# Other start addresses for n2T, nxT and the parts of wv in a graph transformer layer

## The diff under test

Only the allocation changes. The two parts of wv move behind all other weights, 64 bytes further on, and four paddings grow or appear. The table gives the byte of 256 at which a tile begins, with the size of every tile rounded up to 32 bytes; offsets inside the tiles are multiples of 512 bytes.

| product | held / moving tile | before | after | moving less held |
|---|---|---|---|---|
| q, k | wq, wk / nxT | 0 / 224 | 0 / 32 | 224, then 32 |
| v | nxT / wv | 224 / 0 | 32 / 64 | 32, then 32 |
| output | oT / wo | 224 / 0 | 224 / 0 | 32, then 32 |
| first MLP product | w1 / n2T | 0 / 160 | 0 / 32 | 160, then 32 |
| second MLP product | h_hi, h_lo / w2 | 224 / 0 | 224 / 0 | 32, then 32 |
| transpose of n2 | n2 / ident | 128 / 192 | 128 / 0 | 64, then 128 |

```diff
-        hi = {n: sb(f"{n}_hi", list(t.shape), F32R) for n, t in raw.items()}
-        lo = {n: sb(f"{n}_lo", list(t.shape), F32R) for n, t in raw.items()}
+        hi = {n: sb(f"{n}_hi", list(t.shape), F32R) for n, t in raw.items() if n != "wv"}
+        lo = {n: sb(f"{n}_lo", list(t.shape), F32R) for n, t in raw.items() if n != "wv"}
+
+        sb("phase_wv", [P, 16])
+        hi["wv"], lo["wv"] = (sb(f"wv_{part}", [P, DC, D], F32R) for part in ("hi", "lo"))
...
-        sb("phase_oT", [P, 16])
+        sb("phase_oT", [P, 64])
         oT_hi = sb("oT_hi", [P, GG, DC, P], F32R)
...
-        sb("phase_n2T", [P, 8])
+        sb("phase_n2T", [P, 40])
         n2T_hi = sb("n2T_hi", [P, DC, T], F32R)
         n2T_lo = sb("n2T_lo", [P, DC, T], F32R)
-        sb("phase_h", [P, 16])
+        sb("phase_h", [P, 48])
         h = sb("h", [P, 2, 2, T])
```

## What the kernel has to compute

```python
nx = _ln(x, ln1_g, ln1_b)
q, k, v = nx @ wq + bq, nx @ wk + bk, nx @ wv + bv      # split into 8 heads of 32
bias = jnp.where(adj > 0, 0.1 * adj * adj, -jnp.inf)
scores = jnp.einsum('bhqd,bhkd->bhqk', q, k) / np.sqrt(32) + bias
out = jnp.einsum('bhqk,bhkd->bhqd', softmax(scores), v)
x1 = x + (out @ wo + bo)
n2 = _ln(x1, ln2_g, ln2_b)
return x1 + gelu(n2 @ w1 + b1) @ w2 + b2                # w1: 256 x 1024, w2: 1024 x 256
```

## Baseline

| what | value |
|---|---|
| median of 3 runs | 726.17 us (725.74 to 726.75) |
| profiled execution, its own time | 726.38 us |
| its span | 724.6 us |
| granted TensorE clock | 0.999 |
| PE (TensorE matmul) busy | 716.2 us, 99% |
| DVE (VectorE) busy | 604.9 us, 83% |
| ACT (ScalarE) busy | 487.7 us, 67% |
| POOL (GpSimd) busy | 283.3 us, 39% |
| chain that ended last | PE 93%, DVE 3%, DMA 2% |

### Its profile

The page is one execution under the profiler, slowest core; times in us unless marked ns, Lnnn a source line. Parts: engine busy times, 40 slices in busy tenths (PEclk is TensorE's granted clock), DMA queues, the critical chain, the costliest instruction groups (busy, mean ns, idle before and its releaser), DMA issues.

```text
span 724.6 us, 22087 instructions
## 1 busy us (share of the span) xinstructions
PE 716.2 (99%) x7500; PEld 699.4 (97%) x7500; DVE 604.9 (83%) x2161; ACT 487.7 (67%) x1575; POOL 283.3 (39%) x328
## 2 busy tenths in 40 slices
PE   9899999999999999999999999999999999999998
PEld 8889999999999999999999999999999999999997
DVE  4999888898787988878898787988878888877874
ACT  3686757776576776657776576776667776667731
POOL 1354444324444233444324444233443324443310
PEclk9999999999999999999999999999999999999999
DMA  8101111101111110111101111110111101110000
GB/s 289 40 23 39 53 52 53 39 26 36 51 51 51 36 36 29 51 51 51 36 23 43 51 51 51 32 41 29 51 51 51 32 21 50 37 38 31 18 15 30
DMA packets 37539, 33.23 MB, mean 46 GB/s; under 512 B 2304, under 2 KB 37120, under 8 KB 37504
## 3 DMA queue, kind: packets, MB, share of 16 engines
q1 hardware_dynamic: 36416, 31.74, 14.0%
q10 hardware_dynamic: 1088, 1.05, 0.4%
HBM read 24.39 MB, written 8.39 MB: 45 GB/s over the span
## 4 chain that ended last, share of the span: by engine, by line
PE 93%; DVE 3%; DMA 2%; issue 1%; POOL 1%; ACT 0%; SPq 0%; DVEq 0%; POOLq 0%; ACTq 0%
PE step L160 30%; PE mlp L165 25%; PE att L363 7%; PE mix L160 6%; PE mix L165 6%; PE att L165 6%; PE att L354 5%; PE mix L374 4%; PE step L390 3%; PE step L328 2%; DMA x_in<-in_x_dram 1%; DVE sneg L795 1%; DMA cols_in<-in_vec_cols_dram 1%; POOL prob L266 0%; DVE st L749 0%
## 5 line engine op out<-in xcount | busy, mean ns | idle before, releaser
L266 POOL TENSOR_TENSOR prob<-prob,rinv 128x512 f32<-128x512 f32 x128 | 130.4, 1040 | 372.8 <-DVE rinv L802 372.8
L648 ACT ACTIVATE prob<-sneg,mneg 128x128 f32<-128x128 f32 x512 | 198.3, 390 | 3.4 <-DVE mneg L795 1.9
L165 PE MATMUL mlp<-w_lo,h_hi 128*128 128x256 f32 x512 | 145.9, 285 | 0.0
L165 PE MATMUL mlp<-w_hi,h_lo 128*128 128x256 f32 x512 | 143.2, 280 | 0.0
L165 PE MATMUL mlp<-w_hi,h_hi 128*128 128x256 f32 x512 | 142.8, 279 | 0.0
L640 ACT ACTIVATE h<-step,bias_col 128x256 f32<-128x256 f32 x192 | 78.9, 472 | 81.2 <-DVE h_lo L744 44.9
L795 DVE CUSTOM_DVE_ANT_0 sneg<-att,edge_bias 128x128 f32<-128x128 f32 x512 | 114.6, 285 | 0.3 <-issue 0.2
L160 PE MATMUL step<-n2T_hi,w_lo 128*128 128x256 f32 x384 | 110.4, 287 | 0.0
L744 DVE TENSOR_TENSOR h_lo<-h,h_hi 128x512 fp32r<-128x512 f32 x128 | 99.5, 778 | 12.8
L160 PE MATMUL step<-n2T_hi,w_hi 128*128 128x256 f32 x384 | 107.9, 281 | 0.0
L160 PE MATMUL step<-n2T_lo,w_hi 128*128 128x256 f32 x384 | 107.6, 280 | 0.0
(11 more groups left out here) (115 smaller groups left out, 1890.9 us busy)
## 6 DMA issues: line engine op xcount, KB each, us to landing
x_in<-in_x_dram SPq DMA_DIRECT2D x32, 256.0 KB, 2.7
x_res<-in_x_dram SPq DMA_DIRECT2D x32, 256.0 KB, 2.7
out_dram<-y SPq DMA_DIRECT2D x32, 256.0 KB, 2.2
adj_in<-in_adj_dram SPq DMA_DIRECT2D x32, 128.0 KB, 2.5
w_raw<-in_L_gnn_w_dram SPq DMA_DIRECT2D x2, 1024.0 KB, 11.1
wq_raw<-in_L_gnn_wq_dram ACTq DMA_DIRECT2D x1, 256.0 KB, 4.1
wk_raw<-in_L_gnn_wk_dram ACTq DMA_DIRECT2D x1, 256.0 KB, 4.4
wv_raw<-in_L_gnn_wv_dram ACTq DMA_DIRECT2D x1, 256.0 KB, 5.6
```

Source lines behind the costliest of these rows:

```text
L165: mm = nc.tensor.matmul(psum, l, r[:, k, :], start=first and t == 0, stop=last and t == 2, skip_group_check=skip)
L266: pool.tensor_tensor(prob[:, j, heads, :], prob[:, j, heads, :], rinv[:, j, heads].unsqueeze(2).to_broadcast([P, 4, P]), ALU.mult).then_in ...
L648: e = act.activation(prob[:, j, hh, :], sneg[:, j, hh, :], ACT.Exp, bias=mneg[:, j, hh:hh + 1], scale=-1.0, accum_out=lsum[:, j, hh:hh + 1])
```

## A guess before measuring

TensorE was taken to bound the kernel, its chain filling each slot of about 21.8 us. Savings of 0.07 to 0.11 us over 32 slots give 2.2 to 3.5 us, shaded to 2.2: 724.0 us, range 721.8 to 727.4.

## On the chip

New time over old: 0.9978, so close to no change.

The change made the kernel faster by a small, real amount: 724.86 us median of 11 runs (724.0 to 725.99) against 726.39 us before, a ratio of 0.9978 with a 95% interval of 0.9970 to 0.9986. That is 1.5 us less (1.0 to 2.2 us by the interval).

The account below looks back on a forecast made before the run.

Parts of the forecast that it names:

- The doubt: The gap between products may partly be line 160's operand order rather than the address; sum shaded to 2.2 us.
- q and k were to gain 0.04 us a slot: 24 matmuls of q and k, distance 224 to 32: 2.84 us before, a slot saves 0.04 us if distance is the cause.
- 36 matmuls of the first MLP product: First MLP product, distance 160 to 32: these 36 matmuls save 0.02 to 0.03 us a slot.
- The 12 matmuls of that product behind the transposes: Last 12 of the first MLP product, 1.44 us before: save 0.01 to 0.04 us a slot from the distance.
- the silent one: v, output and second MLP product, at distance 32 before and after, served as the comparison; no cost was counted for them.
- Its own sum: Savings on q, k and the first MLP product: 0.07 to 0.11 us a slot, 2.2 to 3.5 us over 32 slots.
- The transposes of n2: Small transposes, distance 64 to 128, 0.58 us for four; nothing counted for their new distance.
- The strongest way to a slower time: Distance 32 is bad for line 160: 72 matmuls a slot take 1 ns more each, 2.3 us, so 728.5 us.

## Looking back

### Why the prediction came out right, and what it missed

The kernel is 1.5 us faster because the q and k projections and the first MLP product issue their matmuls closer together when the moving operand starts 32 bytes of 256 above the held one: q and k went from 118.3 to 116.7 ns a matmul. The chain of waits of a steady slot holds nothing but TensorE, so each nanosecond between two of its starts counts. A slot fell from 21.793 to 21.733 us, and about 31 such slots give 1.9 us. The forecast was 724.0 us, 2.2 us under the time before; the measured 724.86 us, 1.5 us under (ratio 0.9978, 0.9970 to 0.9986), lies in its range.

- The forecast read the pace from three groups of products in the trace of before: 2.80 us for 24 matmuls at distance 32, 2.82 at 160 and 2.84 at 224. It took the distance for the cause, with a doubt that the order of operands might be (line 160, of q, k and the first MLP product, holds the weights and moves the activations). The doubt fell. With the held weights moved and the activations at their old bytes, q and k took 2794 ns for 24 matmuls, where they had taken 2839, and the slot 21.707 us. With the first MLP product put at 224 and q and k at 160, the former took the 2.84 us, and the very sequence of intervals, that q and k had had at 224, and the kernel was slower than before (727.6 against 726.4 us). Not all of it followed the distance: q and k at 160 took 2.86 us, not the 2.82 that the other product had had there, so a distance can have more than one pace.
- q and k were to gain 0.04 us a slot and gained 0.038. The run that moved only nxT and wv shows it to the nanosecond (2839 to 2801 ns), and the run that moved only n2T shows none of it.
- 36 matmuls of the first MLP product were to gain 0.02 to 0.03 us and gained 0.014, since settling into the new pace costs something (with the weights moved instead, it began in that pace and gained 0.03): after the change the first intervals of the block are 125, 116, 118, 116, 118, 118 ns before they reach the mean of 116.7.
- The 12 matmuls of that product behind the transposes were to gain 0.01 to 0.04 us and gained 0.026. The size was right and the reason wrong. With nxT and wv moved alone they gained 0.030 us although their own distance stayed at 160, and in the run that put the output projection at v's bytes they gained another 0.013 us. Before, the block ran at the slower of two paces that were seen at distance 160 (intervals of 122, 120, 116, 117 and 119 ns); with nxT and wv alone moved it ran at the faster (115, 118, 117, 120, 117). What picks the pace lies in the layout, and no run isolated it.
- The step that failed is the silent one: that products already at 32 before and after cost nothing. The output projection rose by 0.011 us, v by 0.0075 and the 12 matmuls behind v by 0.0075, 0.026 us together of the 0.078 us gained on q, k and the first MLP product; the other blocks gave 0.008 us. Over 31 slots the 0.026 us are 0.8 us. The extra lies at the edges of the blocks and not in their pace: v began with 120 and 113 ns before and with 122 and 118 after, and ran at 116.7 ns behind them in both. The distance of these blocks had not changed, but their surroundings had: before, all three stood on the same two bytes (held 224, moving 0, modulo 256), and the change put v alone on 32 and 64. With the output projection moved to these two as well, and v left where it was, the three fell by 7, 5 and 5 ns. So what v pays depends on the blocks around it, and not on its own bytes alone. That the bytes must be equal is not shown: in the two runs that put q, k and the first MLP product at 160 and 224, or at 64 and 0, v also stood at bytes of its own behind an output projection at the old ones, and took 1403 ns, within 1 ns of the 1402 with both alike. The output projection's 0.011 us came back (1412 ns) in the run that moved the weights and left its bytes and those of v alone, so a part of it hangs on q ahead of it, and which part stays open.
- That the forecast came near is in part luck. Its own sum was 2.2 to 3.5 us; it took the lowest value for the doubt about the order of operands, which proved empty, and this stood in for the extra that it had left out. The slots give 1.9 us, and the measured 1.5 us agrees with that within its interval of 1.0 to 2.2 us.
- The transposes of n2, whose distance went from 64 to 128, were to change nothing: 411 ns for four before and after.
- The strongest way to a slower time, that 32 is bad for line 160, is refuted by every run that had it there.

The Trainium skill, page "TensorE: Matmul & The Clock Gate", section "Step-by-step: what each phase is for", says that TensorE reads the moving and the held operand through two independent SBUF ports, so that loading the next weights takes no bandwidth from the running matmul; page "SBUF — State Buffer", section "SBUF: two separate sides", says that on the engine side only the port pair shared by VectorE and GpSimd causes contention, and that "PE, ACT, and DVE's dedicated pair never wait on anyone". Read that way, every distance would cost the same. The traces disagree, by a small amount: 116.7 ns per matmul at a distance of 32 and 120 ns at 0, and the measurement decides. That the two reads are what meets is the natural reading, but only the effect of their relative address is shown.

### What to carry to other kernels

Where TensorE is saturated with pairs of weight load and matmul, the start addresses of its two operands are worth about 3% of the matmul time between the best and the worst of the five distances run here (116.7 and 120.0 ns): compare start-to-start times of products of equal shape in one trace, and give the slow ones the relation of the fast ones. Look at blocks in a row as well, since a block that already has the good relation can lose a few ns at its edges when only the surroundings change. Moving whichever operand leaves the other products' bytes alone gave more here (21.707 us a slot with the weights moved) than moving activations that serve two products (21.733).

### What the runs showed of the hardware that was not expected

- The interval between two float32r matmuls of 256 columns is often not a constant but a repeating sequence: 113, 116, 117, 120 at distance 32 (mean 116.7), five values at 160 and eight at 224, and a constant 120 at 0. The sequence at 224 came in q and k and, in another run, in the first MLP product. Within a trace the slots repeat it within about 1 ns for over 500 us.
- The same distance can run at more than one pace. At 160 it was 117.4 ns in the first MLP product and 118.8 in q and k; at 32 the output projection ran 116, 118, 119 (mean 117.7) in the run with distances 0 and 64, and 113, 116, 117, 120 before. The 12 matmuls of the first MLP product behind the transposes had both paces of 160, one before and the other with nxT and wv moved. What a block finds when it begins seems to pick one. That was not tried by itself.
- Five distances were run in q, k or the first MLP product; in order of their cost for a matmul: 32 (116.7 ns), 64 (117.8), 160 (117.4 or 118.8), 224 (118.3) and 0 (120.0). 96, 128 and 192 were not.
